# Single-head attention scores: the mask added by a TensorE product, the slope split between ScalarE and VectorE

## The diff under test

In the single-head layers TensorE first multiplies a negated identity by the bf16 mask into the bank and then accumulates the score product on it. The sign is turned and the factor 0.2 is folded into the weights, so that the bank holds 0.2 e with the mask subtracted. ScalarE writes Relu(4 x bank) to `score`. VectorE then makes -bank - score and the row's least value of it in one operation, which is also the bias of the exponential; the two old operations L306 and L310 are gone there. The bank is given back after that VectorE operation, which now stands one step later (LEAKY instead of SCORE). The table of times is left as it was, and the four-head layer keeps its form.

```diff
@@ -112,7 +112,7 @@
     prob_ready, pT_ready, pT_copied, out_done = sem("g_prob_ready"), sem("g_pT_ready"), sem("g_pT_copied"), sem("g_out_done")
     outT_copied, back_ready, out_used = sem("g_outT_copied"), sem("g_back_ready"), sem("g_out_used")
     neg_ready, eneg_ready, att_added, bias_added = sem("g_neg_ready"), sem("g_eneg_ready"), sem("g_att_added"), sem("g_bias_added")
-    mask_done = sem("g_mask_done")
+    mask_done, rise_ready = sem("g_mask_done"), sem("g_rise_ready")
     shared = env.gnn = Shared()
     shared.scored, shared.pT_copied, shared.out_used = scored, pT_copied, out_used
 
@@ -125,7 +125,7 @@
 
 
     STATS, NORM, XT, COPY_XT, ROWS, HIGH, LOW, SIDES, WH = 0, 1, 2, 3, 4, 5, 6, 6, 7
-    Z, SCORE, LEAKY, EXP, TRANS, COPY, ATTEND = 7, 7, 8, 12, 13, 13, 14
+    Z, RISE, SCORE, LEAKY, EXP, TRANS, COPY, ATTEND = 7, 7, 7, 8, 12, 13, 13, 14
     LATE, ROW_EXP = 1, 9
     OUT, BACK, FINISH, ELU, UPDATE = [ATTEND + R - 1 + k for k in (0, 1, 2, 3, 4)]
 
@@ -212,18 +212,25 @@
         if (t := tile(l, k, ROW_EXP)) and top_by_row(l):
             h, r = t
             unit = before // R + h
-            eng.wait_ge(top_ready, unit * R + r + 1)
+            eng.wait_ge(scored, unit * R + r + 1)
             if r == 0:
                 wait(eng, out_used, i - 1)
             own = score[:, unit % 2, r, :]
-            nc.scalar.activation(own, own, ACT.Exp, scale=-1.0, bias=neg_top[:, unit % 2, r:r + 1],
+            nc.scalar.activation(own, own, ACT.Exp, scale=-1.0, bias=z_least[:, unit % 2, r:r + 1],
                                  accum_out=rowsum[:, b, r, h:h + 1]).then_inc(prob_ready, 1)
+        if (t := tile(l, k, RISE)) and top_by_row(l):
+            h, r = t
+            n, unit = before + h * R + r, (before // R + h)
+            eng.wait_ge(z_ready, n + 1)
+            wait(eng, pT_ready, n - 2 * R + 1)
+            nc.scalar.activation(score[:, unit % 2, r, :], ps(score_bank("z", n)), ACT.Relu, scale=1 / SLOPE - 1)\
+                .then_inc(rise_ready, 1)
         if (t := tile(l, k, EXP)) and not top_by_row(l):
             h, r = t
             n, unit = before + h * R + r, (before // R + h)
             if r == 0:
 
-                eng.wait_ge(top_ready, 3 * B * R + unit - 3 * B + 1)
+                eng.wait_ge(top_ready, unit - 3 * B + 1)
                 if h == 0:
                     wait(eng, out_used, i - 1)
                 for tile_r in range(R):
@@ -288,7 +295,14 @@
             wait(eng, z_ready, before if heads > 1 else env.gnn_tiles(l))
             nc.vector.tensor_scalar(lhs[:, 0 if heads > 1 else b, :], rows[:, :].bitcast(F32), w.head_lo[heads][:, 0:1],
                                     w.head_hi[heads][:, 0:1], ALU.mult, ALU.add).then_inc(left_side, 1)
-        if t := tile(l, k, SCORE):
+        if (t := tile(l, k, LEAKY)) and top_by_row(l):
+            h, r = t
+            n, unit = before + h * R + r, (before // R + h)
+            eng.wait_ge(rise_ready, n + 1)
+            own = score[:, unit % 2, r, :]
+            nc.vector.tensor_tensor_reduce(out=own, in0=ps(score_bank("z", n)), in1=own, scale=-1.0, scalar=3.0e38,
+                                           op0=ALU.add, op1=ALU.min, accum_out=z_least[:, unit % 2, r:r + 1]).then_inc(scored, 1)
+        if (t := tile(l, k, SCORE)) and not top_by_row(l):
             h, r = t
             n, unit = before + h * R + r, (before // R + h)
             eng.wait_ge(z_ready, n + 1)
@@ -299,15 +313,14 @@
             nc.vector.tensor_tensor_reduce(out=score[:, unit % 2, r, :], in0=ps(score_bank("z", n)), in1=mask[:, b, r * N:(r + 1) * N],
                                            scale=1.0, scalar=3.0e38, op0=ALU.add, op1=ALU.min,
                                            accum_out=z_least[:, unit % 2, r:r + 1]).then_inc(scored, 1)
-        if t := tile(l, k, LEAKY):
+        if (t := tile(l, k, LEAKY)) and not top_by_row(l):
             h, r = t
             n, unit = before + h * R + r, (before // R + h)
             eng.wait_ge(scored, n + 1)
             nc.vector.scalar_tensor_tensor(score[:, unit % 2, r, :], score[:, unit % 2, r, :], SLOPE, score[:, unit % 2, r, :],
                                            ALU.mult, ALU.min)
-            if top_by_row(l) or r == R - 1:
-                rows_of = slice(r, r + 1) if top_by_row(l) else slice(0, R)
-                nc.vector.scalar_tensor_tensor(neg_top[:, unit % 2, rows_of], z_least[:, unit % 2, rows_of], SLOPE, z_least[:, unit % 2, rows_of],
+            if r == R - 1:
+                nc.vector.scalar_tensor_tensor(neg_top[:, unit % 2, :], z_least[:, unit % 2, :], SLOPE, z_least[:, unit % 2, :],
                                                ALU.mult, ALU.min).then_inc(top_ready, 1)
         if last(l, k, FINISH):
             eng.wait_ge(prob_ready, before + T)
@@ -375,12 +388,18 @@
             bank_left(eng, "z", n)
             if h == 0 and r == 0:
                 idle(nc, env, score_bank("z", n), TIMES["fill"]["Z"][l][b])
+                eng.wait_ge(mask_done, B if l else b + 1)
+                if l == 0 and b == 0:
+                    eng.wait_ge(env.ident_done, 2)
+            if top_by_row(l):
+                nc.tensor.matmul(ps(score_bank("z", n)), env.ident_minus[:, :], mask[:, b, r * N:(r + 1) * N], start=True, stop=False)
+            if h == 0 and r == 0:
                 eng.wait_ge(left_side, i + 1)
                 eng.wait_ge(right_side, i + 1)
             if h > 0 and r == 0:
                 eng.wait_ge(heads_ready, 3 * b + h)
             nc.tensor.matmul(ps(score_bank("z", n)), lhs[:, h if heads > 1 else b, r * P:(r + 1) * P], rhs[:, b, :],
-                             start=True, stop=True).then_inc(z_ready, 1)
+                             start=not top_by_row(l), stop=True).then_inc(z_ready, 1)
         if k == XT:
             if l == 0 and b == 0:
                 eng.wait_ge(env.ident_done, 1)
@@ -1488,7 +1507,7 @@
                 ins = nc.gpsimd.tensor_tensor(w.head_hi[heads][:, :], env.ident[:, 32:32 + heads], env.ident[:, 96:96 + heads], ALU.add)
             ins.then_inc(consts, 1)
             eng.wait_ge(consts, 1)
-            for heads in (1, 4):
+            for heads in (4,):
                 nc.gpsimd.tensor_scalar(w.head_lo[heads][:, :], w.head_lo[heads][:, :], -1.0, None, ALU.mult)
                 ins = nc.gpsimd.tensor_scalar(w.head_hi[heads][:, :], w.head_hi[heads][:, :], -1.0, None, ALU.mult)
             ins.then_inc(consts, 1)
@@ -1513,7 +1532,7 @@
         eng.wait_ge(wa_done, k + 1)
         for l in parts[k]:
             wa, part = products(l, k)
-            nc.scalar.copy(w.wa[:, l, :], wa)
+            nc.scalar.mul(w.wa[:, l, :], wa, SLOPE if GNN_HEADS[l] == 1 else 1.0)
             ins = nc.scalar.copy(w.st_const[:, l:l + 1], part)
         ins.then_inc(env.wa_copied, 1)
 
@@ -1568,6 +1587,7 @@
         env.zero_tile = sb("zero_tile", [P, P], BF16)
         env.mask = sb("mask", [P, B, R * N], BF16)
         env.ident, env.minus_half, env.eps = sb("ident", [P, P]), sb("minus_half", [P, R]), sb("eps", [P, R])
+        env.ident_minus = sb("ident_minus", [P, P], BF16)
         env.node_mask = sb("node_mask", [P, B * R])
         env.att, env.neg = sb("att", [P, B, N]), sb("neg", [P, N])
 
@@ -1682,6 +1702,7 @@
             nc.gpsimd.affine_select(out=env.ident[:, :], in_=env.ident[:, :], compare_op=ALU.not_equal, fill=1.0,
                                     base=0, pattern=[[-1, P]], channel_multiplier=1).then_inc(env.ident_done, 1)
             pool.wait_ge(env.ident_done, 1)
+            nc.gpsimd.tensor_scalar(env.ident_minus[:, :], env.ident[:, :], -1.0, None, ALU.mult).then_inc(env.ident_done, 1)
             nc.gpsimd.iota(w.iota[:, :, :], pattern=[[0, R], [1, E]], base=0, channel_multiplier=0,
                            allow_small_or_imprecise_dtypes=True)
             run("gpsimd", pool)
```

## The computation

```python
def gnn(h, adj, W, a):              # per graph: 512 nodes, 128 features; h is layernorm(x)
    Wh = h @ W
    f1, f2 = Wh @ a[:128, 0], Wh @ a[128:, 0]
    e = leaky_relu(f1[:, None] + f2[None, :], 0.2)
    scores = where(adj > 0, e, -9e15)
    return softmax(scores, axis=1) @ Wh   # then elu in layers 0 and 2; x = x + result
```

## The kernel as it stood

| | |
|---|---|
| median of 3 runs | 559.58 us (556.25 to 560.78) |
| profiled execution, slowest core | span 552.0 us (cores 539.9 to 552.0) |
| TensorE matmul busy | 464.7 us (84%) |
| VectorE busy | 397.0 us (72%) |
| ScalarE busy | 326.0 us (59%) |
| L299 (mask, least), 56 tiles | 38.4 us busy, 686 ns each |
| L306 (slope), 56 tiles | 45.0 us busy |
| chain that ended last | PE 27%, DVE 5%, ACT 3% |

### One profiled run, no edit

One profiled execution on the slowest core, in us unless ns is written; L12 is line 12 of the kernel. 1 busy time (PEld: TensorE's weight loads), 2 busy tenths in 40 slices (PEclk: granted clock), 3 DMA queues, 4 the chain that ended last, 5 costly groups with the idle time before them and its releaser, 6 DMA issues. The chain is left out here.

```text
span 552.0 us, 7592 instructions; the slowest of 8 cores (539.9 to 552.0 us)
## 1 busy us (share of the span) xinstructions
PE 464.7 (84%) x2328; PEld 347.8 (63%) x2328; DVE 397.0 (72%) x999; ACT 326.0 (59%) x616; POOL 146.8 (27%) x186
## 2 busy tenths in 40 slices
PE   2774979898687896668899989799888999899995
PEld 1563757565365443547688768577666777677884
DVE  3676256776567789855888779989769745997775
ACT  2365446331253454646977777786654896577782
POOL 3134124262203164410100038837603000300000
PEclk9998799798899999887999999899898999999998
DMA  6640000000460352000312253212000031104220
GB/s 171 164 100 1 1 1 0 2 1 0 123 184 1 88 143 76 2 0 2 94 42 48 50 110 101 57 40 77 1 1 0 2 83 33 40 0 79 52 45 19
DMA packets 29464, 28.08 MB, mean 51 GB/s; under 512 B 5056, under 2 KB 20160, under 8 KB 29424
## 3 DMA queue, kind: packets, MB, share of 16 engines
q1 hardware_dynamic: 29424, 27.60, 20.6%
HBM read 26.96 MB, written 0.62 MB: 50 GB/s over the span
## 5 line engine op out<-in xcount | busy, mean ns | idle before, releaser
L632 DVE TENSOR_TENSOR hl<-m_h,hh 128x512 fp32r<-128x512 f32 x128 | 94.6, 744 | 31.6 <-ACT m_h L548 30.5
L548 ACT ACTIVATE m_h<-bank,m_b 128x512 f32<-128x512 f32 x144 | 98.3, 687 | 20.2 <-PE bank L702 15.5
L547 ACT ACTIVATE hh<-bank,m_b 128x512 fp32r<-128x512 f32 x96 | 66.3, 691 | 38.9 <-PE bank L702 18.5
L299 DVE CUSTOM_DVE_ANT_0 score<-bank,mask 128x512 f32<-128x512 f32 x56 | 38.4, 686 | 25.9 <-PE bank L382 25.8
L712 PE MATMUL bank<-hh,w2h 128*128 128x512 f32 x128 | 52.0, 406 | 4.2 <-DVE hl L632 4.0
L700 PE MATMUL bank<-m_xh,w1h 128*128 128x512 f32 x128 | 54.4, 425 | 0.1
L211 ACT COPY probT<-bank 128x512 f32<-128x512 f32 x56 | 32.8, 586 | 35.5 <-PE bank L412 35.1
L412 PE MATMUL bank<-ident,score 128*128 128x128 f32 x224 | 37.8, 295 | 17.5 <-ACT score L219 8.6
L702 PE MATMUL bank<-m_xh,w1l 128*128 128x512 f32 x128 | 50.9, 398 | 0.0
L714 PE MATMUL bank<-hh,w2l 128*128 128x512 f32 x128 | 50.5, 395 | 0.0
L713 PE MATMUL bank<-hl,w2h 128*128 128x512 f32 x128 | 50.5, 395 | 0.0
(11 more groups left out here) (242 smaller groups left out, 979.4 us busy)
## 6 DMA issues: line engine op xcount, KB each, us to landing
m_w_rows<-expert_weights SPq DMA_DIRECT2D x48, 256.0 KB, 4.5
w_raw<-in_L_ffn_W SPq DMA_DIRECT2D x32, 256.0 KB, 3.8
probT<-in_adj SPq DMA_DIRECT2D x2, 1024.0 KB, 9.6
w_tap<-in_L_ffn_conv_w SPq DMA_DIRECT2D x4, 192.0 KB, 6.0
X<-in_x SPq DMA_DIRECT2D x2, 256.0 KB, 6.3
f_w_raw<-in_L_ffn_w SPq DMA_DIRECT2D x8, 64.0 KB, 2.2
f_w<-in_L_ffn_w SPq DMA_DIRECT2D x8, 64.0 KB, 2.8
out<-X SPq DMA_DIRECT2D x2, 256.0 KB, 4.1
```

Of the source, the lines that this page charges most:

```text
L547: nc.scalar.activation(hh[:, n % HR, :], ps(env.h_bank[use]), ACT.Gelu, bias=w.b1[l][:, g:g + 1])
L548: nc.scalar.activation(h[:, n % HB, :], ps(env.h_bank[use]), ACT.Gelu, bias=w.b1[l][:, g:g + 1]).then_inc(drained, 1)
L632: nc.vector.tensor_tensor(hl[:, n % HR, :], h[:, n % HB, :], hh[:, n % HR, :].bitcast(F32), ALU.subtract)\
```

## Measured

Run time went up by 3.2%.

The changed kernel takes 576.71 us (median of 4 runs, 573.9 to 583.62) against 558.18 us for the kernel before (4 runs). The ratio is 1.0321, with a 95% interval of 1.028 to 1.0361: 18.5 us slower. The prediction was 558.5 us.

The account below looks back on a forecast made before the run. No engine was taken as full; the chain of one tile from engine to engine sets the end. A 6 us gain against a 5 us loss gave about 1 us net gain: 558.5 us, between 550 and 567 us.

Parts of the forecast that it names:

- a merely longer chain: One single-head tile's path through the engines: 0.84 us go, about 0.72 + 0.25 us and one handover come, so slightly longer.
- The bank is held some 0.9 us longer: Score bank in single-head layers: held for two engines' passes instead of one, some 0.9 us longer, delaying the third tile's product.
- loss of 5 us: Over six graph-layers: longer bank hold, with TensorE's extra products where it is the limit, costs 5 us.
- the third tile's product: TensorE's score product of the third tile, claimed to be delayed by the score bank's some 0.9 us longer hold.
- The way to the other side: ScalarE's in-order queue waits in the new pass, holding up work behind: 1.5 us more per six graph-layers, about 568 us.
- Freeing VectorE gains some 6 us: Attention of six graph-layers: less VectorE work frees early time and serves other work sooner, gain 6 x 1 = 6 us.
- Prices: Per single-head tile: ScalarE pass about 0.72 us, 17 us in all; TensorE bf16 product 0.25 us, 6 us in all.

## Afterwards

### Why the prediction was wrong

**The main cause.** The change costs 18.5 us (558.18 to 576.71, ratio 1.0321) because the two PSUM banks that score products and transposes share are given back too late. On the slowest core TensorE's waits for the VectorE pass that frees a bank rose from 6.9 to 26.0 us, while its waits for exponentials of these layers, which a merely longer chain would have raised, fell from 8.6 to 2.2. The bank of a score tile now waits for a ScalarE pass and then a VectorE pass, and both were put late in their engines' lists: the Relu behind the copy and the exponential of older tiles in its step, the VectorE pass one step after the old one. With the Relu moved ahead of copy and exponential the kernel took 564.14 us, and with VectorE's pass moved a step earlier as well 558.49 us, a ratio of 1.0024 (0.9969 to 1.0078), with the mask products, the Relu and the handover all still there; TensorE's waits for that pass were then 6.5 us. The added work is therefore not the cause: less what the freed VectorE gives back, it costs at most 0.8%. In the other direction, the same Relu added to the old kernel at the same late place made it 591.69 us, and at the early place 562.72 us.

TensorE's granted clock differs between the two profiled executions (0.941 to 0.957 before, 0.923 to 0.940 after), and it is not the main cause either. Two cores with nearly the same clock, the first of the kernel before, the second of the changed one, are 22 us apart:

```profile
core 7: 543.9 us, clock 0.941
```

```profile
core 1: 566.0 us, clock 0.940
```

**"The bank is held some 0.9 us longer": this is the step that failed.** That growth, put on each tile, was what the prediction's loss of 5 us rested on. It counted only the Relu's own length and a handover, and not the time that the Relu stands in ScalarE's list. The mean hold grew by 1.3 us (1.41 to 2.72), but for each graph's fourth tile by 2.5 us (2.03 to 4.55), since its Relu began 3.24 us after its product; with the Relu put first it began 0.29 us after it. That tile's bank is the one the second transpose needs, and the copy of the first transpose stands ahead of that Relu, so one delay is passed on to the next. In each of the six graph-layers the slowest core's TensorE waited 2.6 us for the bank ahead of the second transpose, 15.7 us in sum, and the prediction, which looked at the third tile's product, had no such wait. The two transposes started 5.75 us apart instead of 2.35 in the worst of the six graph-layers, and 10.9 us more apart over all six. The prediction gave the whole loss 5 us over six graph-layers; the late places alone cost 17 to 18 (from a ratio of 1.0321 to 1.0024, from 576.71 to 558.49 us). The Trainium skill, page "Perfetto Trace Analysis", section "Tensor Engine Instruction (MATMUL, LD_WEIGHTS)", says that the queues of ScalarE and VectorE keep strict order. The traces agree: in that graph of the changed kernel the fourth tile's Relu, at 172.45 us, had had its product since 169.82, and started only behind the exponential ahead of it (171.74, 0.73 long).

**The way to the other side was named, but too small.** The prediction gave 568 us for ScalarE's queue standing still in the new pass and holding up what is behind it. Such standing still is there: ScalarE idled 6.7 us before the Relu until a score product was done. But the larger part is the reverse: the Relu is held up by what stands ahead of it, and its place alone was worth 10 to 12.6 us. The list order of the diff (copy, exponential, then Relu) shows what it stands behind before any run. The measured 576.71 us lies above that way's 568 as well.

**"Freeing VectorE gains some 6 us": nothing of it is seen.** VectorE did lose 19.1 us of busy time, near the 20 forecast. With both moves made, the kernel is not faster than before (ratio 1.0024, 0.9969 to 1.0078). Whether a gain hides behind an equal cost of the added work was not tried; what is shown is that the two together come to less than 1%.

**Prices.** The Relu took 0.60 us and not 0.72; ScalarE was busy for 12.6 us more, not 17. TensorE's mask products were forecast at 6 us of work; without them the changed kernel took 572.07 us (ratio 1.0261, 1.0202 to 1.032), which overlaps the change itself, so their cost is 3 to 5 us by the middle values, can be anything from nothing to some 7 us, and isn't settled more closely. What share of the 18.5 us belongs to the six filler products, which stand behind the bank's wait, wasn't tried; in the worst graph-layer they took 2.74 us at a granted clock of 0.50, after TensorE had idled 2.62 us, instead of 1.47 us at 1.00.

### What to carry to other kernels

When a buffer's release moves to another engine's operation, look at what stands ahead of that operation in its engine's list, and whether any of it waits for the next user of the same buffers. Here the length of the operation was the smaller part: the same Relu, added to the old kernel, cost 35 us at one place of the list and 5 to 8 us (562.72 us, ratio 1.015) two operations earlier. When an operation that frees something is added to a fixed order, try it early in the list, close behind its input, and move its follower in the same change: VectorE's pass brought nothing clear when it moved alone, and some 6 us once the Relu stood first.

### What was not expected of the hardware

**Clock between the attention layers.** The changed kernel's profiled cores differ in the stretch from 56 to 148 us, the Mamba block, where nothing was changed. Windows of cores 1 and 7 (stretch, PE, PEld, DVE, ACT, POOL busy, granted clock, DMA share, GB/s):

```profile
56.00:148.00 92.00, 76.15 (x381) 55.43 (x381) 55.49 (x168) 36.74 (x88) 31.79 (x54) 0.90 0.00 1
```

```profile
56.00:148.00 92.00, 80.33 (x346) 58.29 (x346) 49.50 (x139) 34.71 (x81) 30.04 (x49) 0.76 0.00 1
```

From layer 0's last division by the row sum to the start of layer 1, core 7 had TensorE's clock at its lower level of 1.2 GHz for 44.4 us and took 99.6 us; core 1 had 17.1 us of it and took 88.8 us. Four of the eight cores had 30.7 us or more of it. In the profile of the kernel before, the cores had 9.3 to 23.0 us. In the profile with both moves one core has 30.7 us too. The cores with more time at the lower level took longer, which fits the 5.8 us by which the two profiled executions part in that block. Why more cores lose the clock there in the changed kernel was not tried.

**ScalarE reads PSUM no slower than SBUF.** The changed kernel has a Relu of the same size with its input in SBUF (L251) beside the one that reads a bank (L226); both write to SBUF (busy us, mean ns of one | idle before):

```profile
L226 ACT ACTIVATE score<-bank 128x512 f32<-128x512 f32 x24 | 14.3, 597 | 6.7 <-PE bank L401 6.7
...
L251 ACT ACTIVATE neg<-att 128x512 f32<-128x512 f32 x4 | 2.5, 635 | 1.2 <-DVE att L337 1.2
```
